# Three moves in an eight-core retention and mixture-of-experts layer: scores between other matmuls, weight gathers ahead of scatters, residual tiles loaded earlier

**Profile.** How to read it: one execution, slowest core, us unless ns; L and a number is a source line. 1 busy time by engine, 2 the same in 40 slices (tenths; PEclk the granted TensorE clock), 3 DMA queues, 4 the chain that set the end, 5 groups by cost and what they waited for, 6 DMA issues and landing times.

```text
span 1456.4 us, 23220 instructions; the slowest of 8 cores (1423.9 to 1456.4 us)
## 1 busy us (share of the span) xinstructions
PE 1258.4 (86%) x7907; PEld 631.0 (43%) x7907; DVE 852.1 (59%) x1348; ACT 409.9 (28%) x468; POOL 328.3 (23%) x537
## 2 busy tenths in 40 slices
PE   0669999999998999999999688998978897998873
PEld 0335555555554545454544343444434443444221
DVE  0548888888887887788787636522212212222697
ACT  0212222222222334344434231122222322232122
POOL 0201111111110222212221400103334434342232
PEclk9989999999999999999999888999899989999997
DMA  9988988989764287567755891258577459563896
GB/s 185 205 195 109 154 149 144 160 145 157 144 131 58 67 121 115 114 131 115 120 99 103 120 176 31 91 205 301 174 242 263 145 182 335 168 215 110 276 326 263
DMA packets 56097, 238.28 MB, mean 164 GB/s; under 512 B 13791, under 2 KB 22367, under 8 KB 50736
## 3 DMA queue, kind: packets, MB, share of 16 engines
q0 software_dynamic: 29552, 153.19, 53.3%
q1 hardware_dynamic: 24128, 75.22, 15.6%
q10 hardware_dynamic: 2304, 8.39, 1.4%
HBM read 360.56 MB, written 96.47 MB: 314 GB/s over the span
## 4 chain that ended last, share of the span: by engine, by line
PE 59%; DMA 17%; DVE 10%; issue 5%; SPq 5%; POOL 2%; ACT 1%; DVEq 0%; POOLq 0%; ACTq 0%
PE pS L516 15%; DMA wring<-wxbf,widx 9%; PE pA L516 7%; PE pB L516 7%; PE pS L733 4%; PE pT L511 3%; DMA ws<-wshr 3%; DMA xtile<-x_pre 3%; PE pS L679 3%; PE pO L516 2%; DMA yb<-ysc 2%; PE pKT L516 2%; PE pA L733 2%; PE pB L733 2%; PE pO L754 2%
## 5 line engine op out<-in xcount | busy, mean ns | idle before, releaser
L390 POOL TENSOR_SCALAR ve<-mv 128x1 f32<-128x1 f32 x112 | 36.2, 323 | 727.4 <-DVE mv L920 727.2
L516 PE MATMUL pS<-wvT,xlnfm 128*128 128x512 bf16 x848 | 194.0, 382 | 0.0
L516 PEld LDWEIGHTS pS<-wvT,xlnfm 128*128 128x128 bf16 x848 | 81.4, 99 | 89.3 <-issue 3.0
L516 PE MATMUL pA<-wkT,xlnfm 128*128 128x512 bf16 x424 | 101.7, 383 | 1.4 <-ACT xlnfm L799 1.4
L516 PE MATMUL pB<-wkT,xlnfm 128*128 128x512 bf16 x424 | 100.2, 379 | 0.0
L733 PE MATMUL pS<-wring,XgT 128*128 128x512 bf16 x384 | 97.4, 399 | 0.0
L488 POOL DMA_INDIRECT ysc<-Yb,ydst x48 | 48.3, 1006 | 201.7 <-DVE Yb L1201 190.8
L917 DVE BATCH_NORM_STATS2 bnb<-xtile 128x6 f32<-128x512 f32 x80 | 55.1, 689 | 56.9 <-DMA vdec_sb<-vdec 39.4
L792 ACT ACTIVATE xln_bf<-xtile,nmr,rstd 128x1024 bf16<-128x1024 f32 x64 | 78.8, 1233 | 12.0 <-POOL nmr L395 12.0
L1208 DVE TENSOR_TENSOR htm<-pB,h 128x512 bf16<-128x512 f32 x24 | 16.6, 692 | 109.3 <-PE pB L733 109.3
L459 POOL DMA_INDIRECT wring<-wxbf,widx x48 | 48.7, 1014 | 127.0 <-DVE tokx L1193 75.7
(11 more groups left out here) (328 smaller groups left out, 2429.4 us busy)
## 6 DMA issues: line engine op xcount, KB each, us to landing
wxbf<-wexp POOLq DMA_DIRECT2D x16, 3072.0 KB, 31.2
xtile<-x_pre SPq DMA_DIRECT2D x48, 512.0 KB, 15.0
xtile<-x_own SPq DMA_DIRECT2D x16, 512.0 KB, 4.0
xscr<-xtile SPq DMA_DIRECT2D x16, 512.0 KB, 14.2
uring<-xscr SPq DMA_DIRECT2D x16, 512.0 KB, 22.6
ya<-ysc SPq DMA_DIRECT2D x16, 512.0 KB, 22.0
yb<-ysc SPq DMA_DIRECT2D x16, 512.0 KB, 23.1
out<-obuf ACTq DMA_DIRECT2D x16, 512.0 KB, 8.3
```

The costliest lines, as they stand in the source:

```text
L516: last = pe.matmul(bank, xf[:, ch * 128:(ch + 1) * 128], wT[wname][:, ch, hf * 512:(hf + 1) * 512], start=(ch == 0), stop=(ch == 7))
```

**Starting point.**

| | us |
|---|---|
| median of 3 runs | 1458.89 (1456.55 to 1478.02) |
| the profiled execution: its own time, its span | 1457.93, 1456.4 |
| own tiles, span 500 to 700: TensorE busy, VectorE busy | 185.8, 160.0 of 200 |
| shared loads, span 820 to 860: TensorE busy, granted clock | 26.5 of 40, 0.79 |
| routed tiles, span 1060 to 1100: TensorE busy, granted clock | 32.5 of 40, 0.91 |
| the end, span 1380 to 1420: VectorE busy, DMA share | 36.1 of 40, 1.00 |

**Computes.**

```python
# x: (2, 8192, 1024); 16 heads of 64; gamma, rope as usual
a = layernorm(x)
q, k = rope(a @ wq.T), rope(a @ wk.T);  v = a @ wv.T
ret = (q @ k.T) / 8 * decay_matrix          # causal, no softmax
u = x + layernorm((ret @ v * silu(a @ wg.T)) @ wo.T)
f = layernorm(u)
w, idx = top2_gate(f)                       # 16 experts, 2 of 4 groups, top 2
y = sum over the 2 experts of w * (silu(f @ We1) * (f @ We3)) @ We2
z = silu(f @ ws1) * (f @ ws3) @ ws2         # shared experts
out = u + layernorm(y + z)
```

**Change tried.** In an own tile the first half of the scores moves between the two halves of the wg matmuls, and the second half goes ahead of the product with the state. VectorE's masks 0 and 1 go ahead of the addition that makes `u`, masks 2 and 3 behind it, and the moments of `u` behind all masks. GpSimd issues the eight loads of the shared ws1 and ws3 behind the last `g_bf`. For a routed tile GpSimd issues the next weight gather ahead of the scatter instead of behind it. The ring of `u` tiles grows from 8 to 14: tiles 4 to 9 are loaded into a weight buffer once routed tile 44 is done, the others are issued six tiles earlier in the last stage; `ya`, `yb`, `acc` and `obuf` move to other buffers.

```diff
-    uring = nc.alloc_sbuf_tensor_at("uring", [128, 8, D], F32, offset=at(Xln2_fm))
-    A.off = ffn_base
+    u_buf = [nc.alloc_sbuf_tensor_at("u_a", [128, 4, D], F32, offset=at(Xln2_fm) + 16384),
+             nc.alloc_sbuf_tensor_at("u_b", [128, 6, D], F32, offset=at(wring[0])),
+             nc.alloc_sbuf_tensor_at("u_c", [128, 4, D], F32, offset=at(Xln2_fm))]
+    A.off = at(wring[1])
     ya = A.alloc("ya", [128, YR, D], F32)
     yb = A.alloc("yb", [128, YR, D], F32)
+    assert A.off <= at(Xg)
+    A.off = at(wring[3])
     acc = A.alloc("acc", [128, 2, D], F32)
     obuf = A.alloc("obuf", [128, 3, D], F32)
-    assert A.off <= at(Xg)
+    assert A.off <= at(wring[3]) + 2 * WROW
+
+    def u_at(t):
+        n = t % 14
+        if n < 4:
+            return u_buf[0][:, n, :]
+        return u_buf[1][:, n - 4, :] if n < 10 else u_buf[2][:, n - 10, :]
...
             def u_load(t):
-                if t >= 8:
-                    sp.wait_ge(s_out, t - 7)
-                sp.dma_start(out=uring[:, (t + 4) % 8, :], in_=xscr_t[:, t, :]).then_inc(s_ul[t % 8], 16)
+                if t >= 14:
+                    sp.wait_ge(s_out, t - 13)
+                sp.dma_start(out=u_at(t), in_=xscr_t[:, t, :]).then_inc(s_ul[t % 14], 16)
 
             sp.wait_ge(s_su3, 32)
             for t in range(4):
+                u_load(t)
+            sp.wait_ge(s_y, 2 * (NRT - LANES + 1))
+            for t in range(4, 10):
                 u_load(t)
             for r in range(4):
                 sp.wait_ge(s_ysc[r], 16 * len(range(r, NRT, 4)))
@@ -373,8 +386,8 @@
                     sp.wait_ge(s_acc, t - YR + 1)
                 sp.dma_start(out=ya[:, t % YR, :], in_=ysc_t[:, 0, t, :]).then_inc(s_yl[t % YR], 16)
                 sp.dma_start(out=yb[:, t % YR, :], in_=ysc_t[:, 1, t, :]).then_inc(s_yl[t % YR], 16)
-                if 2 <= t and t + 2 < NT:
-                    u_load(t + 2)
+                if 2 <= t and t + 8 < NT:
+                    u_load(t + 8)
...
                 if t < NT and t % 2 == 0:
                     expert_cast(8 + t // 2)
-                if t == NT - 1:
-                    pool.wait_ge(s_oq, 2 * NT)
-                    pool.wait_ge(s_ok, 2 * NT)
-                    for c in range(4):
-                        cs = slice(c * 256, (c + 1) * 256)
-                        pool.dma_start(out=ws1[:, :, cs], in_=wshr[:, 0:8, cs]).then_inc(s_ws13[c], 16)
-                        pool.dma_start(out=ws3[:, :, cs], in_=wshr[:, 8:16, cs]).then_inc(s_ws13[c], 16)
                 if t == NT:
                     pool.wait_ge(s_ov, 2 * NT)
                     pool.dma_start(out=ws2[:, :, :], in_=wshr[:, 16:24, :]).then_inc(s_ws2, 16)
@@ -451,6 +457,13 @@
                     pool.tensor_tensor(g_bf.ap().rearrange("p (h d) -> p h d", d=DH),
                                        g_f.ap().rearrange("p (h d) -> p h d", d=DH),
                                        dco_sb[:, t, :][:, :, None].broadcast_to([128, H, DH]), ALU.mult).then_inc(s_gbf, 1)
+                if t == NT - 1:
+                    pool.wait_ge(s_oq, 2 * NT)
+                    pool.wait_ge(s_ok, 2 * NT)
+                    for c in range(4):
+                        cs = slice(c * 256, (c + 1) * 256)
+                        pool.dma_start(out=ws1[:, :, cs], in_=wshr[:, 0:8, cs]).then_inc(s_ws13[c], 16)
+                        pool.dma_start(out=ws3[:, :, cs], in_=wshr[:, 8:16, cs]).then_inc(s_ws13[c], 16)
...
             for j in range(NRT):
                 k = tile_at(j)
+                if j + 4 < NRT:
+                    pool.wait_ge(s_y, 2 * (j + 1))
+                    pool.wait_ge(s_wg[j % LANES], 16 * (j // LANES + 1))
+                    weights(j + 4)
                 pool.wait_ge(s_ye0, j + 1)
                 pool.wait_ge(s_ye1, j + 1)
                 if j >= 4:
@@ -488,10 +505,6 @@
                 pool.indirect_dma_start(out=ysc[:, :], out_offset=off(ap=ydst[:, k:k + 1], axis=0),
                                         in_=Yb[:, j % 4, :], in_offset=None,
                                         bounds_check=last_y, oob_is_err=False).then_inc(s_ysc[j % 4], 16)
-                if j + 4 < NRT:
-                    pool.wait_ge(s_y, 2 * (j + 1))
-                    pool.wait_ge(s_wg[j % LANES], 16 * (j // LANES + 1))
-                    weights(j + 4)
...
-            def attend(t):
+            def attend(t, part):
                 sb, ob = bank_pair(t, 5), bank_pair(t, 6)
 
                 def scores(jj):
...
-                pe.wait_ge(s_tbe, tuse["k", t])
-                if t > 0:
-                    pe.wait_ge(s_ap, 2 * t)
-                scores(0)
+                if part == 0:
+                    pe.wait_ge(s_tbe, tuse["k", t])
+                    if t > 0:
+                        pe.wait_ge(s_ap, 2 * t)
+                    scores(0)
+                    return
+                pe.wait_ge(s_msk, 4 * t + 2)
+                scores(1)
                 pe.wait_ge(s_rbd, 2 * t + 2)
                 pe.wait_ge(s_ove, 2 * t + 2)
                 for j in range(8):
@@ -602,7 +619,6 @@
                               start=(j % 4 == 0), stop=False, skip_group_check=True)
                 values(0)
                 values(1)
-                scores(1)
...
                 for hf in range(2):
                     pe.wait_ge(s_okr, 2 * t + 1 + hf)
                     half("wg", xf, bank_pair(t, 4)[hf], hf).then_inc(s_og, 1)
+                    if hf == 0:
+                        attend(t, 0)
                 if t + 1 < NT:
                     pe.wait_ge(s_xln, NPT + t + 2)
                     to_tbank("T", t + 1, xln_bf[:, (t + 1) % 2, :])
                 if t == 0:
                     pe.wait_ge(s_rev, 4)
-                attend(t)
+                attend(t, 1)
...
+                if t < NT:
+                    sb, ob = bank_pair(t, 5), bank_pair(t, 6)
+
+                def mask(g4):
+                    dve.wait_ge(s_sc, 4 * t + g4 + 1)
+                    dve.tensor_tensor(masked[:, g4, :].rearrange("p (h n) -> p h n", n=128),
+                                      sb[g4 % 2].rearrange("p (h n) -> p h n", n=128), cm4, ALU.mult).then_inc(s_msk, 1)
+
+                if t < NT:
+                    mask(0)
+                    mask(1)
                 if t > 0:
                     xt = xtile[:, (NPT + t - 1) % XR, :]
                     dve.wait_ge(s_ap, 2 * t)
                     dve.tensor_add(xt, xt, ap_f[:, :]).then_inc(s_u, 1)
+                if t < NT:
+                    mask(2)
+                    mask(3)
+                if t > 0:
                     dve.wait_ge(s_u, t)
                     if t > 2:
                         dve.wait_ge(s_nmr3, t - 2)
                     moments((xt[:, 0:512], xt[:, 512:1024]), 6 + (t - 1) % 2, t, s_bn3, s_var3)
                 if t == NT:
                     continue
-                sb, ob = bank_pair(t, 5), bank_pair(t, 6)
-
-                def mask(g4):
-                    dve.wait_ge(s_sc, 4 * t + g4 + 1)
-                    dve.tensor_tensor(masked[:, g4, :].rearrange("p (h n) -> p h n", n=128),
-                                      sb[g4 % 2].rearrange("p (h n) -> p h n", n=128), cm4, ALU.mult).then_inc(s_msk, 1)
-
-                for g4 in range(4):
-                    mask(g4)
...
```

More of the change, by code:

```diff
@@ L309, in build_nc @@
         s_z, s_zr, s_acc, s_yl = sem("z_mm"), sem("z_read"), sem("acc_ready"), tuple(sem(f"ld_y{i}") for i in range(YR))
-        s_ul = tuple(sem(f"ld_u{i}") for i in range(8))
+        s_ul = tuple(sem(f"ld_u{i}") for i in range(14))
         s_bn4, s_var4, s_nmr4, s_ap4 = sem("ln4_bn"), sem("ln4_var"), sem("ln4_nmr"), sem("ln4_applied")
@@ L1235, in _ @@
                     dve.wait_ge(s_ap4, t)
-                    dve.wait_ge(s_ul[(t - 1) % 8], 16 * ((t - 1) // 8 + 1))
-                    dve.tensor_tensor(obuf[:, (t - 1) % 3, :], obuf[:, (t - 1) % 3, :], uring[:, (t + 3) % 8, :],
+                    dve.wait_ge(s_ul[(t - 1) % 14], 16 * ((t - 1) // 14 + 1))
+                    dve.tensor_tensor(obuf[:, (t - 1) % 3, :], obuf[:, (t - 1) % 3, :], u_at(t - 1),
                                       ALU.add).then_inc(s_out, 1)
```

**Outcome.** The edit cost 1.4% of the run time.

The changed kernel is slower: a ratio of 1.0137 to the kernel before, 95% interval 1.0085 to 1.0189, which is 20 us of 1457.72 us. Four runs took 1471.48 to 1501.9 us, median 1490.56. In some executions, whatever the kernel, the cores of one die or of both run at a lower clock and take longer; all ratios here, and medians unless they are said to be of all runs, leave those executions out, and the rows shown are of cores that were not disturbed. The two that are left of the changed kernel took 1471.48 and 1481.93 us. The profiled execution took 1471.48 us with a span of 1469.9 us on core 7.

What follows compares the result with a forecast made beforehand. VectorE and GpSimd were to set the own tiles, and gathers to end the routed tiles' waits. +33 + 3 - 38 - 8 = -10 us gave 1449 us, 8 in 10 between 1415 and 1476.

Steps and rivals of the forecast that it cites:

- The gathers ahead of the scatters: Routed tiles: earlier gathers take 2 to 3 us off each of 13 waits, plus 8 us of clock: -38 us.
- g_bf and the moments: Own tiles: g_bf behind the later moments delays m; a tile goes from 23.9 to about 26 us: +33 us.
- The clock: Own tiles: new waits for m, about 3 us a tile, might halve TensorE's clock: another 25 us, 1474 us.
- The shared loads behind g_bf: Start of the shared matmuls: set by loads that now start behind a g_bf of 1.90 us: +3 us.
- The u tiles: Last stage: six u tiles fewer share a saturated DMA, most of a 10.3 us wait goes: -8 us.

**Why the prediction was wrong.**

The prediction was 1449 us, 10 us faster, between 1415 and 1476; measured was a ratio of 1.0137, some 20 us slower. The main cause is the own tiles: in each of them GpSimd's g_bf (the gate times the decay) came to stand behind the moments of `u`, and TensorE waited for `m`, the product that needs g_bf, 50.4 us in 15 tiles. With g_bf alone moved ahead of the rsqrt of those moments, and everything else as changed, the waits fell to 9.0 us and the kernel took 1432.5 us; with the own part of the change put back it took 1436.4 us, against 1458.2 for the kernel before beside them. The prediction had seen this cost, and went wrong in the step that was to outweigh it, the gathers, and in leaving the clock of the own tiles out of its sum. Each step by itself:

- **The gathers ahead of the scatters: the step that failed by most, -19 us instead of -38.** The prediction took 2 to 3 us off each of 13 waits for expert weights, 30 us in all: 2 for the earlier issue, and up to one more because the scatter's data no longer stood ahead in the queue. It added 8 us for the clock. With the gathers moved alone, a gather was issued 2.0 us earlier, as forecast, but its transfer took no less (median 14.5 us on the chains of all cores, 13.6 before). The waits fell by 16.7 us in the median of the cores, 39.7 to 23.0, where 30 had been counted, and the whole stage by 20.6 us. The clock's share of that is some 6 us by an estimate from the granted clock (18 us lost to it before, 12 after), near the 8 counted. Why each wait fell by about 1.4 us and not by the whole 2.0 was not isolated; that the transfers took 0.9 us longer goes the same way.
- **g_bf and the moments: right, with the clock missing from the sum.** The prediction said that `m` would wait for g_bf, which GpSimd runs behind the rsqrt of moments that the change puts behind four masks, for +33 us. The own tiles, to the first shared matmul, took 40.6 us more. The delay was sized well: g_bf began 5.4 us behind its input instead of 1.2, which is 4.2 us later, where 3.5 to 4 had been counted. That these engines keep their order is what the Trainium skill says in "PSUM — Partial Sum Buffer", section "Engine vs sequencer instructions": "ScalarE/VectorE/GpSimdE queues are strict FIFO." The trace agrees: g_bf's input was complete at 615.9, and it began at 621.23 behind the rsqrt.
- **The clock, named as the way to 1474 us and put at nothing in the sum, came.** After a wait of 3.52 us for `m` the granted clock fell from 1.00 to 0.50. The eight transposes took 1.01 us, against 0.61 without the long wait, and the next eight matmuls 3.05 us, against 1.89 for the eight behind them. That is some 1.6 us of TensorE's time in that tile. Of the two levels, 2.4 and 1.2 GHz, the lower one was granted just after such a wait. The Trainium skill, "TensorE: Matmul & The Clock Gate", section "Part 1: The HAM clock gate", has these two levels too; the granted 0.50 agrees. Between 500 and 800 us the granted clock was 0.94 on every core, 0.99 before. As an estimate, 0.05 of a tile of 27 us is 1.4 us, some 20 us over 15 tiles, where the prediction had named 25. A tile became 2.9 us longer (408.5 against 364.7 us over 15, in the medians of the cores with and without the own part), where about 2.2 had been counted without the clock. So by this estimate the wait alone cost less than the +33 us, some 23 us over 15 tiles, and the total came as near as it did partly by luck.
- **The shared loads behind g_bf: no cost, where +3 us was forecast.** With the own part put back, the time from the first g_bf to the first shared matmul was 383.8 us in the median of the cores, against 384.3 before. The prediction counted only the later start of the loads. It did not count that their issues had held up the last g_bf before: on core 5 the wait for the last `m` fell from 8.7 to 1.2 us, and the wait for the loads rose from 2.0 to 6.4.
- **The u tiles: -3.5 us instead of -8.** The prediction took a wait of 10.3 us for `yb` to be a saturated DMA that fewer loads would relieve. It was the first wait of the stage, for the last scatter (2.1 us) and the first two loads behind it (6.3 us, on core 7 after the change), and fewer u tiles do not touch it: on the eight cores it was 7.9 to 10.3 us before and 7.9 to 10.1 after. Where the 3.5 us came from was not isolated; the two other kernels with 14 u tiles have a last stage of 107.4 and 108.1 us, the one with 8 and the gathers moved 112.0.

The sum was made of the right terms, +33 + 3 - 38 - 8. What came, stage by stage, was +40.6 - 1.3 - 19.4 - 3.5 = +16 us in the medians of the cores' stages of one profiled run each. The sign turned on the two largest terms, the one for the gathers twice too large and the one for the own tiles a fifth too small.

**What to carry to other kernels.**

When instructions change places on one engine, follow what a second engine runs in order behind the result that now comes later. Here moments that nobody hurried for delayed a multiplication that does not use them: it began 5.4 us behind its input instead of 1.2. Move that bystander out of the way: one reordering on GpSimd turned a loss of 20 us into a gain of 28 us (ratio 0.9807, by its interval 14 to 42 us). When a new wait of some 3 us a tile is forecast, put its price in clock into the sum and not beside it: here that was some 20 us. And before a long wait is booked as gain, look up which instruction it stands in front of: the 10.3 us at the start of the last stage were the last scatter and the first loads, not the traffic of the stage.

**What the runs showed of the hardware that was not expected.**

Without a 512 KB scatter issued just ahead of it, a 3 MB weight gather took no less time than with it: 14.5 us in the median of 58 transfers, against 13.6 us of 70, on the chains of all eight cores. So no cost of the data ahead of it in GpSimd's queue was found; what sets the length of the gathers was not isolated.
